# Attention with four heads per block in column quarters, key sums on GpSimd, and a new order of maxima, v and t2

### What does this kernel compute?

```python
x = rmsnorm(x) * (1 + scale) + shift          # scale, shift from a ternary-quantised projection of cond
nx = ada_rmsnorm(x, cond, t1)                 # silu(cond @ w1 + b1) @ w2 + b2 gives scale and shift
q, k, v = nx @ wq + bq, nx @ wk + bk, nx @ wv + bv        # 16 heads of 32, S = D = 512
q, k = q * cos + rotate_half(q) * sin, k * cos + rotate_half(k) * sin
probs = softmax(q k^T / sqrt(32))             # per head, over the keys
x = x + (probs @ v) @ wo + bo
nx = ada_rmsnorm(x, cond, t2)
x = x + (gelu(nx @ w_gate) * (nx @ w_up)) @ w_down        # d_ff = 2048
```

### What does the change do?

- A block is now four heads at one key tile. `probs_v` puts head h in column quarter h % 4 of a ring bank, 32 columns of v and no ones. It is issued between score tiles of the next block (`PV_TURN`).
- The denominators come from `sum_keys`: GpSimd adds the probabilities of two key tiles into one of two buffers (`add_probs`), and a product with ones, again in column quarters, sums over the partitions into a bank of its own (`DEN`). The last two key tiles of the last four heads go to TensorE without the addition.
- VectorE turns and inverts the denominators of four heads at once and divides out of PSUM; the last group goes in two halves of the columns. ScalarE's `copy_pv`, VectorE's `turn_sums` and GpSimd's `divide` are gone.
- Four heads of maxima (`INIT`) come first instead of seven; the rest is spread over nine blocks (`MAX_COUNT`). `AFTER_QK` starts with half a v tile and then maxima.
- The t2 layers put the vector on the weights' side: four products in column quarters give a row of partial sums, ScalarE copies it (`rows`), and four one-column products with `four` add them up.
- Part of the rotation of the third pair of q and k, and all of that of the fourth, moves from VectorE to GpSimd; the stacking puts the two halves of a head on alternating partitions. The first group's maxima rows are copied straight into qS instead of through a DMA; `wo` is loaded and split later, the probabilities get three sets of four tiles.

```diff
-BANKS = 6
+BANKS = 5
+DEN = 5
-LEAD = 7
+INIT = 4
-AFTER_QK = [("v", 0, 0), ("v", 0, 1), ("t2", 0), ("max", 0, 0), ("max", 0, 1), ("max", 1, 0), ("v", 1, 0), ...]
+AFTER_QK = [("v", 0, 0), ("max", 0, 0), ("v", 0, 1), ("max", 0, 1), ("max", 1, 0), ("t2", 0), ("max", 1, 1), ("v", 1, 0), ("max", 2, 0), ("v", 1, 1),
+            ("max", 2, 1), ("max", 3, 0), ("v", 2, 0), ("max", 3, 1), ("t2", 1), ("v", 2, 1), ("mt", 0), ("v", 3, 0), ("v", 3, 1)]
+PV_TURN = [0, 2, 2, 2, 2, 2, 2, 2, 2, 2, 2, 2, 2, 2, 2, 2]
+MAX_COUNT = [7, 7, 6, 6, 6, 6, 2, 5, 3]
+SUM_TURNS = [(0, 0), (0, 1), (1, 0), (1, 1), (2, 0), (2, 1), (3, 0)]
+SUM_STEP = {2: (0, 0), 4: (0, 1), 6: (1, 0), 8: (1, 1), 11: (2, 0), 14: (2, 1), 15: (3, 0)}
 def block_probs(b):
-    return [(2 * (b // 2) + c, 2 * (b % 2) + k) for k in range(2) for c in range(2)]
+    return [(HT * (b // HT) + j, b % HT) for j in range(HT)]
 # SyncE, stacking
-                            at = block_row * HD + c * (HD // 2)
-                            sp.dma_start(dst[at:at + HD // 2, r * HP:(r + 1) * HP, :], qhl[:, n % 2, c, part, :]).then_inc(stacked[n], 16)
+                            at = block_row * HD + c
+                            sp.dma_start(dst[at:at + HD - 1:2, r * HP:(r + 1) * HP, :], qhl[:, n % 2, c, part, :]).then_inc(stacked[n], 16)
 # GpSimd
+            def add_probs(g, part):
+                turn = SUM_TURNS.index((g, part))
+                if turn >= 2:
+                    pool.wait_ge(sum_read, turn - 1)
...
+                for j in range(HT):
+                    h, k = HT * g + j, 2 * part
...
+                    nc.gpsimd.tensor_tensor(prob_sums[turn % 2][:, j, :], prob(h, k), prob(h, k + 1), ALU.add).then_inc(sum_done, 1)
+            rotate(2)
+            rotated_low(2)
+            rotation_products(3)
             negated_maxima(0)
+            rotate(3)
+            rotated_low(3)
+            add_probs(0, 0)
             negated_maxima(1)
+            add_probs(0, 1)
+            negated_maxima(2)
...
 # TensorE
 def t2_layer(n):
-                    mm = mlp_layer(1, 0, ps, range(KT))
...
+                if n % 2:
+                    for m in range(KT):
+                        mm = nc.tensor.matmul(ps[:, m:m + 1], rows[:, m * P:(m + 1) * P], four[:, 0:1], start=True, stop=True)
                 else:
...
+                    for k in range(KT):
+                        at = k if n == 0 else KT + 2 * k + n // 2 - 1
+                        mm = nc.tensor.matmul(ps[HD * k:HD * (k + 1), :], vector[:, k:k + 1].to_broadcast([P, HD]), mods_w[:, at, :], start=True, stop=True)
 def probs_v(b):
...
-                    at = 2 * HD * (h % 2)
-                    mm = nc.tensor.matmul(ring[0][at:at + 2 * HD, :], v[:, k, i, HD * (h % 2):HD * (h % 2 + 2)], probs[:, slot(h, k), :], start=(k == 0), stop=(k == TT - 1))
+                    at = HD * (h % HT)
+                    mm = nc.tensor.matmul(ring[g % 2][at:at + HD, :], v[:, k, HD * h:HD * (h + 1)], prob(h, k), start=(k == 0), stop=(k == TT - 1))
+            def sum_keys(g, source, first, last):
+                if first and g:
+                    pe.wait_ge(den_turn, g)
+                for j in range(HT):
+                    mm = nc.tensor.matmul(bank[DEN][HD * j:HD * (j + 1), :], ones[:, 0:HD], source(j), start=first, stop=last)
+                return mm
 # TensorE, per block
                     scores("probs", h, k)
-                    if b + LEAD < H:
-                        scores("max", b + LEAD, t)
+                    for head, q in block_max(b, t):
+                        if (head, q) == (HP, 0):
+                            for n in (2, 3):
+                                pe.wait_ge(stacked[n], 16 * 6)
+                        scores("max", head, q)
+                    if b and t == PV_TURN[b]:
+                        probs_v(b - 1)
...
+                if b in SUM_STEP:
+                    g, part = SUM_STEP[b]
+                    summed_probs(g, part, part == 1)
 # ScalarE, per block
-                if b >= 2:
-                    act.wait_ge(pv_done, b - 1)
+                if b > 3:
+                    act.wait_ge(pv_done, b - 2)
+                    # and, ahead of each exponential j of the block:
+                        act.wait_ge(sum_done, HT * ((b - 3) // 2) + j + 1)
```

More of the change, by code:

```diff
@@ L66, in ring_uses @@
     uses = [("proj", m, r, c) for m, r in PAIRS_KQ for c in range(2)]
[L67 to L71, removed]
+    return uses + [("v", t) for t in range(TT)]
 def within_step(h):
@@ L116, in block_probs, with block_max @@
 def block_probs(b):
-    return [(2 * (b // 2) + c, 2 * (b % 2) + k) for k in range(2) for c in range(2)]
-def bank_uses():
-    uses = [("max", h, t) for h in range(LEAD) for t in range(TT)]
+    return [(HT * (b // HT) + j, b % HT) for j in range(HT)]
+def block_max(b, t):
+    counts = MAX_COUNT[b] if b < len(MAX_COUNT) else 0
+    first = INIT * TT + sum(MAX_COUNT[:b])
+    units = [divmod(first + i, TT) for i in range(counts)]
+    return units[t * counts // TT:(t + 1) * counts // TT]
+def bank_uses():
+    uses = []
+    for kind, *which in AFTER_QK:
+        if kind == "max":
+            uses += [("max", which[0], 2 * which[1] + i) for i in range(2)]
+        elif kind != "v":
+            uses.append((kind, *which))
     for b in range(H):
@@ L126, in bank_uses @@
             uses.append(("probs", h, k))
-            if b + LEAD < H:
-                uses.append(("max", b + LEAD, t))
+            uses += [("max", *unit) for unit in block_max(b, t)]
+        uses += within_step(b)
+        uses += after_step(b)
     return uses
@@ L169, in block_kernel @@
         rope = sb("rope", [P, 3, S])
-        ones = sb("ones", [P, P])
+        ones, four = sb("ones", [P, P]), sb("four", [P, 1])
+        rows = sb("rows", [P, D])
         vecs = sb("vecs", [P, VEC_N])
@@ L318, in _, with stack @@
             sp.dma_start(kS[96:128, :, :], w["pick"]).then_inc(pick_in, 16)
+            sp.dma_start(stage_qkvo[3], w["wqkvo"][3]).then_inc(staged_qkvo[3], 16)
             sp.wait_ge(w_lo, 2 * KT)
-            for n, (m, r) in enumerate(PAIRS_KQ):
+            def stack(n):
+                m, r = PAIRS_KQ[n]
                 dst = kS if m == "k" else qS
@@ L339, in load_group @@
                 sp.dma_start(stage[g % 4], w["gud"][g]).then_inc(group_in[g % 4], 16)
-            maxima(0)
-            maxima(1)
+            stack(0)
+            stack(1)
+            stack(2)
+            stack(3)
             sp.wait_ge(w_lo, 3 * KT)
             load_group(3)
+            maxima(1)
+            sp.wait_ge(*bank_read("t2", 4))
+            load_group(0)
+            load_group(1)
             maxima(2)
             maxima(3)
[L347 to L350, removed]
+            for g in range(1, KT):
                 sp.wait_ge(mrow_in[g], 16)
             sp.wait_ge(pick_in, 16)
-            sp.wait_ge(pv_done, H)
+            sp.wait_ge(sum_read, 8)
             load_group(2)
@@ L367, in _ @@
             nc.gpsimd.memset(nm[:, :, :, :], 0.0).then_inc(memory_set, 1)
+            nc.gpsimd.memset(four[:, :], 0.0).then_inc(four_set, 1)
+            for k in range(KT):
+                pool.wait_ge(four_set, k + 1)
+                nc.gpsimd.memset(four[HD * k:HD * k + 1, :], 1.0).then_inc(four_set, 1)
+            pool.wait_ge(four_set, 1 + KT)
             pool.wait_ge(half_set, 1)
@@ new lines, in rotation_products @@
+            def rotation_products(n):
+                for c in range(2):
+                    pool.wait_ge(*ring_read("proj", *PAIRS_KQ[n], c))
+                pool.wait_ge(q_sum, 2 * n)
+                for c in range(2):
+                    ins = nc.gpsimd.tensor_tensor(q_cosined[:, c, :], qb[:, n % 2, c, :], rope[:, 0, :], ALU.mult)
+                ins.then_inc(q_cos, 1)
+                for c in range(2):
+                    ins = nc.gpsimd.tensor_tensor(q_sined[:, c, :], qb[:, n % 2, c, :], rope[:, 1 + c, :], ALU.mult)
+                ins.then_inc(q_sin, 1)
@@ new lines, in rotate, with rotated_low @@
+            def rotate(n):
+                pool.wait_ge(q_cos, n + 1)
+                pool.wait_ge(q_sin, n + 1)
+                for c in range(2):
+                    pool.wait_ge(q_hi, 2 * (n - 1) + c + 1)
+                    pool.wait_ge(q_lo, 2 * (n - 1) + c + 1)
+                    nc.gpsimd.tensor_tensor(q_rot[:, c, :], q_cosined[:, c, :], q_sined[:, 1 - c, :], ALU.add).then_inc(q_sum, 1)
+            def rotated_low(n):
+                for c in range(2):
+                    pool.wait_ge(q_hi, 2 * n + c + 1)
+                    pool.wait_ge(stacked[n - 2], 16 * 6)
+                    nc.gpsimd.tensor_tensor(qhl[:, n % 2, c, 1, :], q_rot[:, c, :], qhl[:, n % 2, c, 0, :], ALU.subtract).then_inc(q_lo, 1)
@@ L403, in _ @@
+            add_probs(2, 0)
+            add_probs(2, 1)
+            add_probs(3, 0)
             inverse(2)
@@ L411, in ring_turn, with bank_turn @@
                 return ring[k], ring_filled[k]
```

(162 more changed lines are left out.)

177 lines of the change are left out of this document (76 added, 101 removed).

### Where does the old version spend its time?

The page is one execution under the profiler, slowest core; times in us unless marked ns, Lnnn a source line. Parts: engine busy times, 40 slices in busy tenths (PEclk is TensorE's granted clock), DMA queues, the critical chain, the costliest instruction groups (busy, mean ns, idle before and its releaser), DMA issues.

```text
span 304.6 us, 3806 instructions; the slowest of 8 cores (302.2 to 304.6 us)
## 1 busy us (share of the span) xinstructions
PE 275.7 (91%) x1420; PEld 134.7 (44%) x1420; DVE 181.5 (60%) x284; ACT 142.4 (47%) x226; POOL 12.4 (4%) x26
## 2 busy tenths in 40 slices
PE   0389959999999998999998898999999999999995
PEld 0288933447445443222323453444444444444442
DVE  0294978897999578862427769973525343431113
ACT  1623757543416475769877715661515151521110
POOL 0002100000000002020100020000000000000000
PEclk9999999997799999999999799999999999999999
DMA  5999998199920350006906051298000000000003
GB/s 160 352 335 324 331 275 238 36 121 121 120 34 5 69 158 0 19 0 141 289 3 197 12 160 47 60 297 263 4 1 0 0 2 0 0 2 0 0 0 138
DMA packets 8272, 32.86 MB, mean 108 GB/s; under 512 B 1184, under 2 KB 4896, under 8 KB 6176
## 3 DMA queue, kind: packets, MB, share of 16 engines
q1 hardware_dynamic: 8256, 32.64, 41.0%
HBM read 27.92 MB, written 1.05 MB: 95 GB/s over the span
## 4 chain that ended last, share of the span: by engine, by line
PE 68%; DVE 12%; DMA 9%; ACT 5%; SPq 3%; issue 2%; POOL 0%; DVEq 0%; ACTq 0%; POOLq 0%
PE ring L417 19%; PE pair L652 13%; PE pair L417 12%; PE ring L539 9%; DMA mods_w<-in_t 6%; DVE mx L1071 4%; PE pair L509 3%; PE pair L507 3%; DMA attn_area<-qhl 2%; PE pair L549 2%; PE pair L609 2%; PE ring L609 2%; ACT osb L798 1%; PE ring L425 1%; DVE attn_area L963 1%
## 5 line engine op out<-in xcount | busy, mean ns | idle before, releaser
L1071 DVE TENSOR_REDUCE mx<-pair 128x1 f32<-128x512 f32 x64 | 39.4, 683 | 7.4 <-PE pair L507 7.1
L652 PE MATMUL pair<-hT,attn_area 128*128 128x512 f16 x192 | 43.6, 379 | 0.0
L417 PE MATMUL pair<-nx,attn_area 128*128 128x512 f16 x168 | 38.1, 379 | 1.0 <-DVE nx L1017 0.5
L417 PE MATMUL ring<-nx,attn_area 128*128 128x512 f16 x168 | 37.4, 379 | 0.0
L791 ACT ACTIVATE probs<-pair 128x512 f32<-128x512 f32 x64 | 33.1, 603 | 2.6 <-PE pair L509 2.4
L539 PE MATMUL ring<-probs,v 128*64 128x512 f32 x128 | 31.0, 604 | 2.0 <-ACT osb L798 2.0
L652 PEld LDWEIGHTS pair<-hT,attn_area 128*128 128x128 f16 x192 | 18.8, 98 | 22.7
L417 PE MATMUL ring<-nx,wqkvo 128*128 128x512 f16 x96 | 23.8, 413 | 3.3 <-DVE nx L1015 3.1
L417 PEld LDWEIGHTS pair<-nx,attn_area 128*128 128x128 f16 x168 | 16.0, 98 | 22.0 <-DVE nx L1017 2.9
L872 ACT CAST hT<-qb 128x512 f16<-128x512 f32 x16 | 9.9, 618 | 33.4 <-DVE qb L1223 32.0
L417 PEld LDWEIGHTS ring<-nx,attn_area 128*128 128x128 f16 x168 | 16.4, 98 | 19.8
(11 more groups left out here) (141 smaller groups left out, 350.3 us busy)
## 6 DMA issues: line engine op xcount, KB each, us to landing
mods_w<-in_gud SPq DMA_DIRECT2D x4, 1536.0 KB, 7.9
mods_w<-in_t SPq DMA_DIRECT2D x1, 3072.0 KB, 15.7
attn_area<-qhl SPq DMA_DIRECT2D x24, 128.0 KB, 6.9
stage<-in_gud SPq DMA_DIRECT2D x2, 1536.0 KB, 8.7
probs<-in_gud SPq DMA_DIRECT2D x2, 1536.0 KB, 8.2
probs<-in_w_proj SPq DMA_DIRECT2D x4, 512.0 KB, 9.0
mods_w<-in_t SPq DMA_DIRECT2D x1, 2048.0 KB, 19.7
attn_area<-in_wqkvo SPq DMA_DIRECT2D x2, 1024.0 KB, 23.2
```

The lines of the kernel that those rows point to most:

```text
L417: mm = nc.tensor.matmul(ps, lhs(p, k), rhs(q, k), start=(k == 0 and p + q == 0), stop=(k == KT - 1 and (p, q) == PARTS[-1]))
L652: mm = nc.tensor.matmul(bank[m], wdn[:, f // GF % 4, p, f % GF, m * P:(m + 1) * P], hT[:, q, f % 3, :], start=(f == 0 and p + q == 0), sto ...
L1071: nc.vector.tensor_reduce(mx[:, h, t:t + 1], bank[n], AX_X, ALU.max).then_inc(bank_free[n], 1)
```

### What were the times without the change?

| | |
|---|---|
| time, median of 3 runs | 306.54 us (306.46 to 307.6) |
| profiled execution | 306.85 us, span 304.6 us (cores 302.2 to 304.6) |
| granted TensorE clock, mean of the cores | 0.983 to 0.994 |
| busy: TensorE / VectorE / ScalarE / GpSimd | 275.7 / 181.5 / 142.4 / 12.4 us |
| TensorE, share of the chain that ended last | 68% |

### What happened to the run time?

The edit saved 3.5% of the run time.

The changed kernel takes 295.94 us (median of 8 runs, 295.73 to 297.37) against 306.67 us beside it; the ratio is 0.9646, with a 95% interval of 0.9623 to 0.9670, so 10.7 us less. The profiled execution has a span of 294.4 us on its slowest core (292.4 to 294.4 us over the cores) against 304.6 us.

What follows compares the result with a forecast made beforehand. The prediction took TensorE's own work to bound the kernel, with VectorE's row maxima close behind. Savings of 6.8 and 6 us less costs of 4 and 2 us gave 7 us, hence 299.5 us, between 294.5 and 306.0 us.

Steps and rivals of the forecast that it cites:

- TensorE sets the pace from the projections to the output projection: Between projections (70 us) and output projection (169 us), TensorE is busy almost without a gap and its own work bounds the kernel.
- Four heads overlap in column quarters, so a block takes half: Probabilities-by-v products on TensorE: 16 blocks fall from 31.0 us, 1.94 us each, to about 15.5 us.
- Products with v and key sums together save 6.8 us: On TensorE: 31.0 us of v products, less 15.5 for the new blocks and 8.7 for nine groups of denominators.
- The wide t2 layers save 6 us of TensorE's work: t2 layers: 4.0 + 8.0 us of one-column products become three wide groups and 12 one-column products, 6 us.
- 4 us of that saving are lost as a wait for the stacked heads: Before the first maxima only half a v tile stands ahead, so about 4 us of t2 saving becomes waiting.
- VectorE's maxima set the pace for heads 0 to 11, at 0.68 us each: After the first-maxima wait, VectorE's row maxima of heads 0 to 11 set the pace, about 0.68 us each.
- Heads 8 and up cost 2 us by waiting for GpSimd's rotation: Heads 8 and up wait for a rotation GpSimd makes at 1.27 us an operation, costing perhaps 2 us.
- GpSimd's 28 key sums fit: GpSimd's 28 additions of probabilities at 1.27 us each need 36 us, which fits.
- If quarters overlap only two at a time, 313 us: Strongest way to end slower (slower 0.15): v products stay 31 us, sums add 17 us, time about 313 us.

### Why was the prediction right, and where it was not?

It forecast 299.5 us, 294.5 to 306.0, faster with 0.76; the measured time is 295.94 us. The main cause is the one it gave: TensorE sets the pace from the projections to the output projection, and the change took 10.4 us off its busy time (275.7 to 265.3 us) while the span fell by 10.2 us. Putting one part of that work back cost nearly all of its own time: half columns instead of quarters added 13.9 us of products and the kernel took 309.26 us, 13.3 us more; nine groups of key sums turned into 16 added 6.2 us and 302.41 us were measured, about 6 us more.

- *Four heads overlap in column quarters, so a block takes half.* Right: 1.00 us from start to start instead of 1.87 us. The Trainium skill, "TensorEngine Tiling (Array Packing)", section "Theoretical Speedup", gives up to 2 times for a dimension of at most 64 and up to 4 times for one of at most 32. By that rule the step between the two is up to 2 times; the trace comes near it with 1.87 / 1.00.
- *Products with v and key sums together save 6.8 us.* Mis-sized: from start to next start 29.9 us (16 x 1.87) became 15.8 us for the blocks and 8.6 us for the nine groups of sums, a saving of 5.4 us. The prediction took the 31.0 us of busy time, in which each block's end overlaps what follows, and half of it for the new blocks.
- *The wide t2 layers save 6 us of TensorE's work.* Mis-sized too: measured by starts it is 11.0 - 6.4 = 4.6 us. The clock, which no term held, adds to their worth: behind the 4.0 us of one-column products the granted clock was 0.59 for 7 us, and with wide products it stays at 1.00 there. With one-column products put back in one long lot and eight small ones, two cores had no transfer of note to wait for; they took 98.8 and 99.2 us from the v projection to the end of the output projection where the changed kernel takes 91.7 to 92.0 us, about 7 us more, of which 5 us are the products themselves. With three long lots the kernel took 308.9 us.
- *4 us of that saving are lost as a wait for the stacked heads.* This is the step that failed: the wait is 0.58 us. The prediction took the heads to be there no earlier than before, when a transfer landed in 6.9 us, and passed over the alternating partitions, with which it lands in 2.5 us. With neighbouring partitions put back into the changed kernel, TensorE waited 5.28 us there, the clock was 0.50 behind the wait, and the kernel took 303.1 us; so the wait was reasoned well for a transfer that no longer existed, and it would have cost 7 us, not 4.
- *VectorE's maxima set the pace for heads 0 to 11, at 0.68 us each.* One takes 684 ns, but they did not set the pace: VectorE waited 13.5 us for TensorE's tiles, and TensorE 0.2 us for a maximum.
- *Heads 8 and up cost 2 us by waiting for GpSimd's rotation.* That wait did not come. A wait of 1.90 us came elsewhere: a PSUM bank is given back only after ScalarE's fourth copy of the maxima rows. Behind it the clock was 0.76 for 7 us. In the kernel with three long lots of one-column products the same wait is followed by no fall on three of the eight cores, so what makes the clock fall there is not shown.
- *GpSimd's 28 key sums fit.* Right: 1.27 us each as a rule, and TensorE's waits in this stage are 5.0 us with them and 4.8 us with all sums on TensorE.
- *If quarters overlap only two at a time, 313 us.* With the products with v two at a time the kernel took 309.26 us, 0.8% slower than before, as that branch said; the sums' own groups of four kept their quarters there. The 313 us do not follow from the branch's own terms: without the 6.8 us saved and with 17 us of sums the forecast of 299.5 us becomes about 323 us.

What came about can be read from the two traces as a closed sum. From the first v product to the end of the output projection TensorE takes 101.9 us before and 91.7 us after, 10.2 us less, as much as the spans differ. The products and sums are 5.4 us of it and t2 is 4.6 us. The rest nearly cancels: the v projection takes 0.9 us less (11.6 to 10.7 us), the output projection 0.2 us less, the waits 0.1 us less (5.2 to 5.0 us), and the two kinds of score products 1.2 us more (32.0 to 33.2 us). The clock is inside these figures and no further term beside them. The forecast came out 3.6 us too high because the two costs that it charged (4 and 2 us) did not come and the two savings that it counted on were each 1.4 us smaller. That the time lies so near is in part luck: errors of 6 and 2.8 us pulled against each other.

What stays open: why the score products take 1.2 us more, what makes the clock fall behind the wait of 1.90 us, and what the new order of maxima and v is worth by itself, which no run tested alone.

### What carries over to other kernels?

Where an engine is busy without gaps, count its work from start to next start and believe that a saving there arrives; then ask what the new order waits for first, and check every transfer on that edge for its shape, since a layout worth nothing in the old order (0.9984, 0.9958 to 1.0010) can be worth 7 us in the new one. Products of 128 partitions with one column were dear twice here, by their own time and by the clock behind a long lot: put the vector on the weights' side, or break them into short lots. When a kernel is taken apart for a test, look at what else stands in the same DMA queue.

### What did the runs show of the hardware?

TensorE can be shown as busy throughout and still lose its clock: with three lots of 16 float32 products with one column, the granted clock was 0.79 over the second lot and 0.50 for the 5 us behind it.

Work on GpSimd can slow VectorE. While GpSimd adds probabilities, VectorE's split of `wo`, an operation with two operands in SBUF, takes 1,755 ns at the median:

```profile
L1110 DVE SCALAR_TENSOR_TENSOR wqkvo<-stage_o,wqkvo x4: 1297/1755/1767, 129.3 to 138.0; 128x512 f16<-128x512 f32 x4
```

With the key sums all on TensorE and GpSimd idle, the same four take 686 ns (name, least, median and most, first and last start):

```profile
L1103 DVE SCALAR_TENSOR_TENSOR wqkvo<-stage_o,wqkvo x4: 681/686/686, 133.0 to 138.5; 128x512 f16<-128x512 f32 x4
```

The maxima, which read PSUM, stay at 684 ns with GpSimd at work. No cost of it shows here: from 95 us to the end of the output projection TensorE's waits for VectorE add up to 0.2 us.
